# x W1 as plain float32 products, orders and tiles apart, product banks emptied in TensorE's order

## The chip, the cores and the metric

One core of one Trainium2 chip runs the whole program. The metric is the device time in microseconds of one execution; the median of three runs is given. The engines are TensorE (PE in the profile, its weight loads PEld), VectorE (DVE), ScalarE (ACT), GpSimd (POOL) and SyncE (SP); SP, ACT and POOL also issue transfers (DMA).

## The reference

Four graph layers over N = 10000 nodes with 512 features and E = 5000 edges, each followed by a residual and a layer norm:

```
x = layernorm(x + L0(x))   # two GCN convolutions: h = x @ W1 (512 -> 256), scaled, gathered, summed by dst; then W2
x = layernorm(x + L1(x))   # two relational layers; their weights: w = einsum('rb,bio->rio', att, basis), 30 bases of 512x512
x = layernorm(x + L2(x))   # attention over edges
x = layernorm(x + L3(x))   # mean aggregation, two dense products, silu
```

All arrays are float32. Only three things matter here: the first product h = x @ W1, scaled by node (`dinv`); the mixing of the 30 bases into the relational weights for both layers; and the ordering of the edges by destination (D) and by type and source (S), which all later layers gather and scatter by.

## The kernel before

The program has two blocks. `prepare` (lines 35 to 682) orders the edges, mixes the bases, and makes h. The block of layers follows when every engine and transfer of `prepare` has ended. The change is in `prepare` alone.

**Three streams in `prepare`.** (a) *Mixes*: 2 x 32 loads of 960 KB of bases by SP into two buffers (line 682; load k waits until product k - 2 is done), four column-tiled float32 products into one bank (`mix`, line 534), a copy out by ScalarE (`keep_mix`, line 436), and after every second one four stores that ScalarE itself issues. Mix k also waits for the copy of mix k - 1. (b) *Tiles*: 79 tiles of 128 nodes. POOL loads x into four buffers (`load_x`) and stores h (`store_h`); TensorE turns a tile with four transposes into one bank (`turn`, line 544); ScalarE writes its high part as float32r (`take_high`), VectorE its low part by a subtraction (`take_low`, line 197); TensorE makes three products for each of four slices of 128 features, high x high, high x low, low x high (`dense`, line 552); ScalarE scales the result into the h tile (`scale_h`). (c) *Orders*: VectorE makes one-hot tables of the edges, TensorE counts, prefixes, looks up and reorders with small products (`count`, `look_up`, `order`).

**What sets their order.** It is written out by hand in each engine's queue. TensorE does 10 mixes early (`MIX_D` = 5 ahead of the count of S, 5 behind), then prefix and table products, then 40 steps of lookup: even steps take a tile, odd ones a mix. Then `tiles_until` runs tiles, and `mixes_by(c)` says how many mixes are done by tile c: one a tile during the lookups, then two for three tiles until all 64 are done, at tile 69. TensorE stops at three places for VectorE's operands: for the ordering of D, for that of S, and for the sorted ids. Where these lie among the tiles is recorded while VectorE's queue is written (`tiles_at`), because VectorE's queue has its `take_low` steps at fixed places between the steps of the orders (`tiles(1)`).

In ScalarE's queue, step c of the tiles is: scale h of tile c - 2, take the high part of tile c, then copy the banks of the mixes of the step. On TensorE the product of tile c - 1 waits until h of tile c - 2 is scaled, since there is one bank for h. POOL loads x tile c and stores h tile c - 4 alternately. When VectorE has the transposed ids, POOL stores them, waits for that, and broadcasts them to all partitions (`spread_ids`), all in the queue of the x tiles. VectorE then compares neighbours (`same_run`, line 418).

W1 is loaded into the space of the h tiles and split into `W1_hi` (ScalarE, line 467) and `W1_lo` (VectorE, line 300).

Of the kernel before, what the change touches and what calls it, by code (L numbers as in the profile page):

```python
# [17 lines left out]
MIX_D, MIX_PLACE = 5, 10  # L18
# [16 lines left out]
def prepare(nc, persist, src, dst, edge_type, edge_weight, mixed_w, att, basis, x, W1, h_rows):  # L35
# [14 lines left out]
    with ctx:  # L50
# [80 lines left out]
        xT_hi, xT_lo = sb("xT1_hi", [128, 2, DM], F32R), sb("xT1_lo", [128, 2, DM], F32R)  # L131
        W1_hi, W1_lo = sb("W1_hi", [128, 4, DH], F32R), sb("W1_lo", [128, 4, DH], F32R)
# [27 lines left out]
        W1_loaded, W1_high = sem("W1_loaded"), sem("W1_high")  # L160
        x_loaded = [sem(f"x_loaded{s}") for s in range(4)]
        h_stored = [sem(f"h_stored{s}") for s in range(4)]
        x_turned, x_high, x_split, h_done, h_scaled = (sem(n) for n in ("x_turned", "x_high", "x_split", "h_done", "h_scaled"))
        mark, tiles_at = {}, {}

        def mixes_by(c):

            if c < ET // 2:
                return MIX_PLACE + c + 1
            return min(2 * CHUNKS, MIX_PLACE + ET // 2 + (2 * (c + 1 - ET // 2) + 2) // 3)  # L170
# [7 lines left out]
        def _(dve):  # L178
# [17 lines left out]

            def take_low(c):

                dve.wait_ge(x_high, c + 1)
                nc.vector.tensor_tensor(xT_lo[:, c % 2, :], ps_xT[:, :], xT_hi[:, c % 2, :].bitcast(F32), ALU.subtract).then_inc(x_split, 1)  # L200

            def tiles(count):
                for _ in range(count):
                    take_low(at[0])
                    at[0] += 1
# [93 lines left out]
            dve.wait_ge(W1_high, 1)  # L299
            mark["W1 split"] = link(nc.vector.tensor_tensor(W1_lo[:, :, :], h_tiles[:, :, :], W1_hi[:, :, :].bitcast(F32), ALU.subtract))  # L300
# [27 lines left out]
            at = [0]  # L328
            for t in range(ET):
                halve(t)  # L330
                rest(t)
                if t:
                    pick(t - 1)
                    tiles(t % 2)
# [3 lines left out]
            for n, d in enumerate("DS"):  # L338

                link(nc.vector.tensor_tensor(  # L340
                    same[:, :, :], key_bc[d][0:EP, 0:EDGES].rearrange("p (t q) -> p t q", q=EP),
                    edge[:, n, :].unsqueeze(2).broadcast_to([EP, ET, EP]), ALU.is_equal))
                tiles(1)
                link(nc.vector.tensor_tensor(same[:, :, :], same[:, :, :],
                                             earlier[0:EP, 0:EP].unsqueeze(1).broadcast_to([EP, ET, EP]), ALU.mult))
                tiles(1)
                link(nc.vector.reduce_sum(in_tile[d][:, :], same[:, :, :], AX.X))
                tiles(1)

            for d in "DS":  # L350
                link(nc.vector.tensor_tensor(rank_i[:, :], found[d][:, :], in_tile[d][:, :], ALU.add))
                link(nc.vector.tensor_scalar(rank_p[:, 0, :], rank_i[:, :], 127, None, ALU.bitwise_and))
                link(nc.vector.tensor_scalar(rank_p[:, 1, :], rank_i[:, :], 7, None, ALU.logical_shift_right))
                link(nc.vector.tensor_copy(rank_f[:, :, :], rank_p[:, :, :]))
                link(nc.vector.tensor_tensor(
                    oh_pl[d][:, :, :], iota[0:EP, 0:128].unsqueeze(1).broadcast_to([EP, ET, 128]),
                    rank_f[:, 0, :].unsqueeze(2).broadcast_to([EP, ET, 128]), ALU.is_equal))
                tiles(1)
                link(nc.vector.tensor_tensor(
                    oh_ph[:, :, :], iota[0:EP, 0:S_TILES].unsqueeze(1).broadcast_to([EP, ET, S_TILES]),  # L360
                    rank_f[:, 1, :].unsqueeze(2).broadcast_to([EP, ET, S_TILES]), ALU.is_equal))

                link(nc.vector.tensor_scalar(value[:, 0, :], edge[:, 0 if d == "D" else 1, :], 1.0, None, ALU.add))
                link(nc.vector.tensor_scalar(value[:, 1, :], edge[:, 3 if d == "D" else 0, :], 1.0, None, ALU.add))
                for n in range(2):
                    split([v_part[:, m, n, :] for m in range(2)], None, value[:, n, :])
                tiles(1)
                for m in range(2):
                    for n in range(2):
                        step = link(nc.vector.tensor_tensor(  # L370
                            wide[d][m][:, :, n, :], oh_ph[:, :, :],
                            v_part[:, m, n, :].unsqueeze(2).broadcast_to([EP, ET, S_TILES]), ALU.mult))
                    tiles(1)
                if d == "D":
                    for m in range(3):
                        step = link(nc.vector.tensor_tensor(
                            wide["D"][m][:, :, 2, :] if m < 2 else wide_rest, oh_ph[:, :, :],
                            w_part[:, m, :].unsqueeze(2).broadcast_to([EP, ET, S_TILES]), ALU.mult))
                mark["ordering operands " + d], tiles_at["ordering operands " + d] = step, at[0]
                tiles(1)  # L380

            tiles(2)
            for d in "DS":
                dve.wait_ge(pe_steps, ORDER_D if d == "D" else ORDER_S)
                values = 3 if d == "D" else 2
                source = ps_sort if d == "D" else ps_tot
                mark["sorted " + d] = link(nc.vector.tensor_copy(
                    sorted_f[d][:, 0:values, :], source[:, 0:values * S_TILES].rearrange("p (a c) -> p a c", a=values)))
                tiles_at["sorted " + d] = at[0]
                count = tag[d].tiles  # L390
                link(nc.vector.tensor_scalar(tag[d].gather[:, :], sorted_f[d][:, 1, 0:count], -1.0, 0.0, ALU.add, ALU.max))
                if d == "D":
                    link(nc.vector.tensor_scalar(P.receivers[:, :], sorted_f[d][:, 0, 0:count], -1.0, 0.0, ALU.add, ALU.max))
                    link(nc.vector.tensor_copy(P.weights[:, :], sorted_f[d][:, 2, 0:count]))
                tiles(1)
# [4 lines left out]
            tiles_at["transposed"] = at[0]  # L400
            tiles(1)
# [10 lines left out]
            tiles(3)  # L412
            dve.wait_ge(flags_loaded, 32)
            for d in "DS":
                m = tag[d].tiles * 128
                ids = ids_f[d]
                tiles(1)
                link(nc.vector.tensor_tensor(tag[d].same_run[:, 0:m], ids[:, 1:m + 1], ids[:, 0:m], ALU.is_equal))
                link(nc.vector.memset(tag[d].same_run[:, m:m + 1], 0.0))
            tiles(NODE_STEPS - at[0])  # L420

        @block.scalar
        def _(act):
# [26 lines left out]
            def take_high(c):  # L450
                act.wait_ge(x_turned, c + 1)
                if c >= 2:
                    act.wait_ge(h_done, c - 1)
                nc.scalar.activation(xT_hi[:, c % 2, :], ps_xT[:, :], ACT.Copy).then_inc(x_high, 1)  # L454
# [8 lines left out]
            for k in range(MIX_PLACE):  # L463
                keep_mix(k)
                if k == MIX_PLACE - 2:
                    act.wait_ge(W1_loaded, 16)
                    nc.scalar.activation(W1_hi[:, :, :], h_tiles[:, :, :], ACT.Copy).then_inc(W1_high, 1)
            act.wait_ge(dve_steps, mark["node columns"])
            for c in range(NODE_STEPS):
                if c >= 2:  # L470
                    scale_h(c - 2)
                take_high(c)
                for k in range(mixes_by(c - 1), mixes_by(c)):
                    keep_mix(k)
            for c in range(NODE_STEPS - 2, NODE_STEPS):
                scale_h(c)
# [4 lines left out]
        def _(pool):  # L481
# [23 lines left out]
            def spread_ids():  # L505

                pool.wait_ge(dve_steps, mark["transposed"])
                for d in "DS":
                    pool.dma_start(seg_dram[d][1:].rearrange("(h l) -> h l", l=128), idsT[d][0:tag[d].tiles, :])\
                        .then_inc(stored, 16)  # L510
                    pool.dma_start(seg_dram[d][0:1].rearrange("(a n) -> a n", a=1), minus7[:, :]).then_inc(stored, 16)
                pool.wait_ge(stored, 4 * 16)
# [9 lines left out]
            pool.dma_start(h_tiles[:, :, :], W1.rearrange("(k p) n -> p k n", p=128)).then_inc(W1_loaded, 16)  # L522
            for c in range(4, NODE_STEPS + 4):
# [3 lines left out]
                if c == tiles_at["transposed"] + 2:  # L527
                    spread_ids()
# [4 lines left out]
        def _(pe):  # L533
# [10 lines left out]
            def turn(c):  # L544
                pe.wait_ge(x_loaded[c % 4], 16 * (c // 4 + 1))
                if c:
                    pe.wait_ge(x_split, c)
# [4 lines left out]
            def dense(c):  # L552
                pe.wait_ge(x_split, c + 1)
                if c:
                    pe.wait_ge(h_scaled, c)
                for k in range(DM // 128):
                    cut = slice(k * 128, (k + 1) * 128)
                    nc.tensor.matmul(ps_h[:, 0:DH], xT_hi[:, c % 2, cut], W1_hi[:, k, :], start=k == 0, stop=False)
                    nc.tensor.matmul(ps_h[:, 0:DH], xT_hi[:, c % 2, cut], W1_lo[:, k, :], start=False, stop=False)
                    last = nc.tensor.matmul(ps_h[:, 0:DH], xT_lo[:, c % 2, cut], W1_hi[:, k, :], start=False, stop=k == 3)  # L560
# [40 lines left out]
            for k in range(MIX_D, MIX_PLACE):  # L601
# [6 lines left out]

            pe.wait_ge(dve_steps, mark["node tables"])
# [20 lines left out]

            pe.wait_ge(dve_steps, mark["node columns"])
            for t in range(ET):
                look_up(t)
                count_on(t)
# [6 lines left out]
            for d in "DS":  # L641
                tiles_until(tiles_at["ordering operands " + d])
# [16 lines left out]
            tiles_until(tiles_at["sorted S"])  # L659
# [1185 lines left out]
```

## Time and profile before

| | us |
|---|---|
| median of 3 runs (3013.62 to 3019.57) | 3014.91 |
| profiled execution | 3017.31 |
| its span | 3015.5 |
| last store of h issued in the profile | 522.8 |
| first instruction of the block of layers | 531.8 |
| TensorE busy over the span | 2261.7 (75%) |
| VectorE busy | 1962.1 (65%) |
| ScalarE busy | 1185.9 (39%) |
| GpSimd busy | 1152.6 (38%) |
| mean transfer rate | 187 GB/s |

The profile is one execution. Times count from the start of the span. PEclk is the clock granted to TensorE as a share of full speed (2.4 GHz; half of it is 1.2). The DMA share is the mean busy share of the 16 transfer engines. A row of a timeline gives start and duration in us, the engine, the line, the operation, what it writes and reads, the count of merged instructions, and in brackets the idle time of the engine ahead of it and what ended that. A row of waits gives who waited for whom: total us, times, longest. A float32 product that isn't a transpose shows as two matmul instructions.

### The profile page before, as it was taken

The page shows a single profiled execution, that of the slowest core. Times are in us where ns is not written, and L with a number is a line of the kernel's source. Part 1 is how long each engine was busy: PE and PEld are TensorE (multiplying, and loading weights), DVE is VectorE, ACT ScalarE, POOL GpSimd, SP SyncE. Part 2 cuts the span into 40 slices and gives each one's busy share as a digit, 9 for nine tenths or more (in the row PEclk, how much of TensorE's full clock was granted, in tenths as well). Part 3 has the DMA queues.
Part 4 walks back from the last instruction along what each step waited for, and adds up shares of the span by engine and source line. Part 5 has one row for each costly group of instructions (what it writes and reads, how often), then busy time and mean ns, then how long its engine had stood idle before and what let it go on. Part 6 is the DMA issues. An engine that isn't in the chain of part 4 may idle for free. (4 is left out here: it accounts for less than half of the span.)

```text
span 3015.5 us, 48301 instructions
## 1 busy us (share of the span) xinstructions
PE 2261.7 (75%) x11650; PEld 1784.1 (59%) x11650; DVE 1962.1 (65%) x4350; ACT 1185.9 (39%) x2202; POOL 1152.6 (38%) x1338
## 2 busy tenths in 40 slices
PE   5676567601799998989979979999808900499998
PEld 2355455300488886867768868888606700387886
DVE  7457221467677776868756654444598977666887
ACT  0222123401577776545545541111102233335776
POOL 3111122566655553767711122222000067433665
PEclk9797789555699999999989989999958955699999
DMA  7896787676566665787867762222104489645887
GB/s 217 205 249 170 221 232 195 201 219 198 176 201 200 202 198 190 145 143 144 143 221 245 244 223 87 90 85 83 38 0 133 136 314 353 241 164 192 276 267 228
DMA packets 278610, 562.98 MB, mean 187 GB/s; under 512 B 41862, under 2 KB 84490, under 8 KB 270202
## 3 DMA queue, kind: packets, MB, share of 16 engines
q1 hardware_dynamic: 210714, 398.06, 41.9%
q0 software_dynamic: 63152, 158.25, 21.0%
q10 hardware_dynamic: 4656, 5.64, 0.7%
q8 instruction: 38, 0.62, 0.1%
q14 instruction: 50, 0.41, 0.0%
HBM read 395.21 MB, written 193.51 MB: 195 GB/s over the span
## 5 line engine op out<-in xcount | busy, mean ns | idle before, releaser
L1231 PE MATMUL pM<-w_hi,xT_hi 128*128 128x512 f32 (+1 forms) x1766 | 739.4, 419 | 2.6 <-DVE xT_lo L1531 1.9
L1234 PE MATMUL pM<-w_hi,xT_lo 128*128 128x512 f32 (+1 forms) x1766 | 697.8, 395 | 0.0
L1233 PE MATMUL pM<-w_lo,xT_hi 128*128 128x512 f32 (+1 forms) x1766 | 696.2, 394 | 0.0
L1124 POOL DMA_INDIRECT rows<-rows_r,last_D x316 | 343.3, 1086 | 429.9 <-DMA rows_r<-rows 341.4
L1234 PEld LDWEIGHTS pM<-w_hi,xT_lo 128*128 128x128 f32 x1766 | 334.8, 190 | 79.6
L1231 PEld LDWEIGHTS pM<-w_hi,xT_hi 128*128 128x128 f32 x1766 | 336.0, 190 | 63.2 <-DVE xT_lo L1531 4.1
L1233 PEld LDWEIGHTS pM<-w_lo,xT_hi 128*128 128x128 f32 x1766 | 337.3, 191 | 58.1
L1194 POOL TENSOR_TENSOR rstd<-ve,half 128x1 f32<-128x1 f32 x316 | 206.6, 654 | 351.5 <-DVE ve L1628 350.3
L1219 PE MATMUL pT<-ident,rows 128*128 128x128 f32 x1112 | 164.5, 278 | 233.7 <-DMA rows<-rows_x,gather_D 186.9
L1462 ACT ACTIVATE rows<-y,nb,rstd 128x512 f32<-128x512 f32 x316 | 254.4, 806 | 122.4 <-DMA rows_x<-rows 63.4
L1219 PEld LDWEIGHTS pT<-ident,rows 128*128 128x128 f32 x1112 | 137.6, 143 | 266.8 <-issue 235.0
L1219 PE MATMUL pT<-ident,y 128*128 128x128 f32 x656 | 134.6, 325 | 213.7 <-ACT y L1427 209.8
L1558 DVE TENSOR_TENSOR_SCAN scan<-same_run_D,scan,pT 128x128 f32<-128x128 f32 (+1 forms) x468 | 190.6, 463 | 84.2 <-PE pT L1219 82.3
L1379 ACT ACTIVATE xT_hi<-pT 128x512 fp32r<-128x512 f32 (+1 forms) x237 | 124.8, 527 | 294.4 <-PE pT L1219 294.4
L1219 PEld LDWEIGHTS pT<-ident,y 128*128 128x128 f32 x656 | 85.0, 160 | 252.9 <-issue 201.3
L1379 ACT ACTIVATE xT_hi<-scan 128x512 fp32r<-128x512 f32 x164 | 103.6, 632 | 314.5 <-PE pM L1234 292.6
L1617 DVE BATCH_NORM_STATS2 stats<-y 128x6 f32<-128x512 f32 x316 | 218.1, 690 | 0.2
L1124 POOL DMA_INDIRECT rows<-rows_x,gather_D x80 | 87.2, 1089 | 320.1 <-PE pT L1219 294.9
L1231 PE MATMUL pM<-w_hi,rT_hi 128*128 128x512 f32 x476 | 186.7, 392 | 0.0
L1234 PE MATMUL pM<-w_hi,rT_lo 128*128 128x512 f32 x476 | 186.1, 391 | 0.0
L1233 PE MATMUL pM<-w_lo,rT_hi 128*128 128x512 f32 x476 | 185.2, 389 | 0.0
L200 DVE TENSOR_TENSOR xT_lo<-ps_xT,xT_hi 128x512 fp32r<-128x512 f32 x79 | 54.6, 691 | 192.4 <-ACT xT_hi L454 191.9
(295 smaller groups left out, 4456.3 us busy)
## 6 DMA issues: line engine op xcount, KB each, us to landing
rows<-rows_x SPq DMA_DIRECT2D x316, 256.0 KB, 3.8
bases<-in_L_gnn_basis_dram SPq DMA_DIRECT2D x64, 960.0 KB, 9.4
rows_x<-rows SPq DMA_DIRECT2D x237, 256.0 KB
rows_r<-rows SPq DMA_DIRECT2D x80, 256.0 KB
low_bc<-in_x_dram POOLq DMA_DIRECT2D x79, 256.0 KB, 7.5
rows<-in_x_dram SPq DMA_DIRECT2D x79, 256.0 KB, 2.8
rows_a<-rows SPq DMA_DIRECT2D x79, 256.0 KB, 2.7
rows<-rows_a SPq DMA_DIRECT2D x79, 256.0 KB, 2.7
```

What stands on the lines that cost most here:

```text
L200: nc.vector.tensor_tensor(xT_lo[:, c % 2, :], ps_xT[:, :], xT_hi[:, c % 2, :].bitcast(F32), ALU.subtract).then_inc(x_split, 1)
L1124: pool.indirect_dma_start(out=tile[:, ring.slot(p, step), 0:width], out_offset=None, in_=source, in_offset=bass.IndirectOffsetOnAxis(ap=ta ...
L1194: nc.gpsimd.tensor_tensor(rstd[:, s:s + 1], ve[:, s:s + 1], half[:, 0:1], ALU.pow).then_inc(rstd_ready.sem, 1)
L1219: last = nc.tensor.transpose(pT[:, s, k * 128:(k + 1) * 128], tile[:, k * 128:(k + 1) * 128], P.ident[:, :])
L1231: nc.tensor.matmul(dst[:, 0:width], hi[:, at], high_w(k), start=begin and k == 0, stop=False, skip_group_check=not begin)
L1233: nc.tensor.matmul(dst[:, 0:width], hi[:, at], low_w(k), start=False, stop=False, skip_group_check=not begin)
L1234: last = nc.tensor.matmul(dst[:, 0:width], lo[:, at], high_w(k), start=False, stop=k == k_tiles - 1, skip_group_check=not begin)
L1379: nc.scalar.activation(xT_hi[:, s2, 0:width], source, ACT.Relu if p == "N5" else ACT.Copy).then_inc(high.sem, 1)
L1462: nc.scalar.activation(outs[:, stored.slot(p, step), :], y[:, s, :], ACT.Identity, scale=rstd[:, s:s + 1], bias=nb[:, s:s + 1]).then_inc(f ...
L1558: last = nc.vector.tensor_tensor_scan(scan[:, s2, k * 128:(k + 1) * 128], side.same_run[:, bass.ds(step.number(0, 128), 128)], pT[:, s2, k ...
L1617: nc.vector.bn_stats(stats[:, s, :], y[:, s, :]).then_inc(bn_done.sem, 1)
```

## The change

1. `dense` makes four plain float32 products per tile, from one float32 x tile (`xT`) and W1 as loaded (`W1_sb`, a buffer of its own). High and low parts are gone, for x on ScalarE and VectorE, and for W1.
2. VectorE's queue holds orders only; no step of the tiles stands between them. The places where TensorE takes up the ordering operands and the ids are constants: tile 34 (D), 42 (S), 48 (ids).
3. 12 mixes instead of 10 are done ahead of the lookups: one between prefix and table products, one ahead of the first lookup. After the lookups the other 32 are spread evenly over the 59 tiles that remain.
4. ScalarE's step c is: copy the turned tile c, scale h of tile c - 1, then copy the banks.
5. POOL stores the ids at step 52 and broadcasts them at step 54, with x loads and h stores between. The count after the last lookup step is left out.

```diff
-MIX_D, MIX_PLACE = 5, 10
+MIX_D, MIX_S, MIX_PLACE = 5, 10, 12
+TILES_BY = {"D": 34, "S": 42, "ids": 48}
...
-            return min(2 * CHUNKS, MIX_PLACE + ET // 2 + (2 * (c + 1 - ET // 2) + 2) // 3)
+            return MIX_PLACE + ET // 2 + (c + 1 - ET // 2) * (2 * CHUNKS - MIX_PLACE - ET // 2) // (NODE_STEPS - ET // 2)
...
-            def take_low(c):
-
-                dve.wait_ge(x_high, c + 1)
-                nc.vector.tensor_tensor(xT_lo[:, c % 2, :], ps_xT[:, :], xT_hi[:, c % 2, :].bitcast(F32), ALU.subtract).then_inc(x_split, 1)
...
-                    tiles(t % 2)
...
-                tiles(1)
...
-            def take_high(c):
+            def keep_x(c):
                 act.wait_ge(x_turned, c + 1)
                 if c >= 2:
                     act.wait_ge(h_done, c - 1)
-                nc.scalar.activation(xT_hi[:, c % 2, :], ps_xT[:, :], ACT.Copy).then_inc(x_high, 1)
+                nc.scalar.activation(xT[:, c % 2, :], ps_xT[:, :], ACT.Copy).then_inc(x_kept, 1)
...
             for c in range(NODE_STEPS):
-                if c >= 2:
-                    scale_h(c - 2)
-                take_high(c)
+                keep_x(c)
+                if c >= 1:
+                    scale_h(c - 1)
                 for k in range(mixes_by(c - 1), mixes_by(c)):
                     keep_mix(k)
...
-                if c == tiles_at["transposed"] + 2:
+                if c == TILES_BY["ids"] + 4:
+                    store_ids()
+                if c == TILES_BY["ids"] + 6:
                     spread_ids()
...
             def dense(c):
-                pe.wait_ge(x_split, c + 1)
+                pe.wait_ge(x_kept, c + 1)
                 if c:
                     pe.wait_ge(h_scaled, c)
+                else:
+                    pe.wait_ge(W1_loaded, 16)
                 for k in range(DM // 128):
-                    cut = slice(k * 128, (k + 1) * 128)
-                    nc.tensor.matmul(ps_h[:, 0:DH], xT_hi[:, c % 2, cut], W1_hi[:, k, :], start=k == 0, stop=False)
-                    nc.tensor.matmul(ps_h[:, 0:DH], xT_hi[:, c % 2, cut], W1_lo[:, k, :], start=False, stop=False)
-                    last = nc.tensor.matmul(ps_h[:, 0:DH], xT_lo[:, c % 2, cut], W1_hi[:, k, :], start=False, stop=k == 3)
+                    last = nc.tensor.matmul(ps_h[:, 0:DH], xT[:, c % 2, k * 128:(k + 1) * 128], W1_sb[:, k, :],
+                                            start=k == 0, stop=k == DM // 128 - 1)
...
+            mix(MIX_S)
             pe.wait_ge(dve_steps, mark["node tables"])
...
+            mix(MIX_S + 1)
             pe.wait_ge(dve_steps, mark["node columns"])
...
-                tiles_until(tiles_at["ordering operands " + d])
+                tiles_until(TILES_BY[d])
                 pe.wait_ge(dve_steps, mark["ordering operands " + d])
```

## Rows read from the trace of the kernel before

**Rows 1.** Busy by stretch: PE, PEld, DVE, ACT, POOL (instructions); PEclk, DMA share, GB/s.
```profile
90.00:106.00 16.00, 6.31 (x24) 4.14 (x25) 7.62 (x29) 1.85 (x3) 0.00 (x0) 0.50 0.61 145
106.00:112.00 6.00, 5.52 (x33) 3.27 (x32) 3.59 (x15) 1.19 (x2) 0.54 (x1) 0.51 0.23 64
112.00:155.00 43.00, 32.16 (x290) 22.52 (x288) 24.71 (x105) 12.45 (x25) 7.52 (x14) 1.00 0.96 246
155.00:215.00 60.00, 46.25 (x378) 33.58 (x378) 32.33 (x139) 16.07 (x32) 11.82 (x22) 0.91 0.97 252
215.00:274.00 59.00, 35.31 (x224) 24.92 (x224) 55.63 (x37) 14.94 (x29) 11.82 (x22) 0.87 0.89 232
274.00:292.00 18.00, 16.13 (x129) 12.97 (x130) 0.28 (x2) 0.60 (x1) 0.00 (x0) 0.50 0.04 17
292.00:312.00 20.00, 13.87 (x98) 10.19 (x98) 19.45 (x21) 5.75 (x11) 4.30 (x8) 0.93 0.75 192
312.00:324.00 12.00, 10.70 (x84) 7.32 (x84) 0.57 (x1) 0.47 (x1) 1.07 (x2) 0.64 0.37 114
324.00:359.00 35.00, 26.58 (x181) 19.14 (x179) 8.41 (x23) 11.13 (x22) 10.69 (x20) 0.91 0.79 209
359.00:381.00 22.00, 1.02 (x5) 1.02 (x6) 0.00 (x0) 0.22 (x1) 1.07 (x2) 0.55 0.99 327
381.00:400.00 19.00, 12.98 (x83) 10.23 (x83) 13.95 (x8) 5.17 (x11) 4.29 (x8) 0.86 0.71 195
400.00:500.00 100.00, 73.53 (x501) 53.31 (x501) 16.16 (x24) 32.12 (x63) 24.12 (x45) 0.92 0.91 239
500.00:523.00 23.00, 19.58 (x149) 17.52 (x148) 5.98 (x9) 9.21 (x18) 8.36 (x17) 1.00 0.41 126
```

**Rows 2.** Timeline of TensorE at the prefix products.
```profile
93.85 1.16 PE L604 MATMUL ps_tot<-total,below 128*128 128x237 f32 x2
94.80 1.00 PE L605 MATMUL ps_tot<-runsum,ones 128*128 128x237 f32 x2
95.59 0.43 PE L606 MATMUL ps_sort<-runsum,ones 128*128 128x1 f32 x2
```

**Rows 3.** Timeline of TensorE: one mix, and one late tile.
```profile
495.58 1.07 PE L540 MATMUL ps_mix<-bases,factors 120*32 120x512 f32 x8
...
511.01 0.36 PE L558 MATMUL ps_h<-W_hi,xT_hi 128*128 128x256 f32 x1 [0.22 <-ACT low_bc L461]
...
512.52 0.60 PE L549 MATMUL ps_xT<-ident,low_bc 128*128 128x128 f32 x4
513.34 0.36 PE L558 MATMUL ps_h<-W_hi,xT_hi 128*128 128x256 f32 x1 [0.22 <-ACT low_bc L461]
```

**Rows 4.** Groups of VectorE's instructions, 215 to 274: busy, mean ns, idle before.
```profile
L200 DVE TENSOR_TENSOR xT_lo<-ps_xT,xT_hi 128x512 fp32r<-128x512 f32 x10 | 6.9, 692 | 2.9 <-ACT xT_hi L454 2.6
```

**Rows 5.** Timeline of VectorE: first and last order of D.
```profile
215.24 5.37 DVE L340 TENSOR_TENSOR same_or_place<-key_bc_D,edge 125x5000 bf16<-125x5000 int32 x1
...
272.36 1.91 DVE L376 TENSOR_TENSOR key_bc_S<-oh_ph,w_part 125x1680 bf16<-125x1680 bf16 x1
```

**Rows 6.** Timeline of ScalarE at the last bank.
```profile
496.71 0.60 ACT L442 ACTIVATE mixed<-ps_mix 128x512 f32<-128x512 f32 x1 [2.38 <-PE ps_mix L540]
497.34 1.32 ACTq L448 DMA_DIRECT2D rows_mixed<-mixed  x4
498.76 0.47 ACT L461 ACTIVATE low_bc<-ps_h,dinv 128x256 f32<-128x256 f32 x1 [1.46 <-issue]
```

**Rows 7.** Waits from 400 to 500.
```profile
PE ps_h L558 <- ACT low_bc L461: 23.1, 18, 2.9
```

**Rows 8.** Waits from 274 to 400.
```profile
PE ps_xT L549 <- DMA low_bc<-in_x_dram: 23.4, 1, 23.4
```

**Rows 9.** x loads by issue, 155 to 215, then 215 to 274: count, KB, us to landing.
```profile
low_bc<-in_x_dram POOLq DMA_DIRECT2D x11, 256.0 KB, 9.1
...
low_bc<-in_x_dram POOLq DMA_DIRECT2D x11, 256.0 KB, 6.0
```

## What is predicted for the time after

> **What bounds the kernel now.** I read the page's slices first, for where the preparation ends (the change touches only this stage) and that its transfers are busy with breaks. Then the busy time by stretch over the preparation [rows 1]: the column to look at is the DMA share. It is 0.96 and 0.97 from 112 to 215 us, while the lookups run, so there the transfers are the bound (246 to 252 GB/s), and TensorE with 46.25 of 60 us has room. Elsewhere they stand still. Idle transfer time is width x (1 - share), stretch by stretch: 6.2 (90 to 106), 4.6 (106 to 112), 1.7, 1.8, 6.5 (215 to 274), 17.3 (274 to 292), 5.0, 7.6 (312 to 324), 7.3, 0.2, 5.5 (381 to 400), 9.0 (400 to 500), 13.6 (500 to 523): 86.3 us idle, 346.7 us busy out of 433. The change moves the same bytes (it loads x, W1 and the bases once, as before), so the 346.7 us stay, and the question is how much of the 86.3 goes.
>
> The reasons for the idle time come from the waits and the timelines. From 215 to 274 VectorE is busy 55.63 of 59 us [rows 1]: each x tile needs a 0.69 us subtraction there [rows 4], queued behind orders of up to 5.4 us, and TensorE can't turn the next tile before. From 274 to 292 TensorE does the ordering products of D with all buffers already full, so nothing is loaded (share 0.04). From 500 to 523 no bases are left, only x tiles at 2.33 us each [rows 3]. In ScalarE's queue a scaling of h stands behind the copy of a product bank and, every second time, four DMA issues of 1.32 us [rows 6]; TensorE waited 23.1 us for it between 400 and 500 [rows 7].
>
> **The parts of the change.** *Plain float32 products.* Per tile twelve matmuls go and four come. The twelve take 512.52 - 511.01 = 1.51 us at the full level [rows 3]. A plain float32 product of 256 columns onto 128x128 weights is not in the trace; the nearest are products of 237 columns at the half level (1.2 GHz): start to start 0.79 us (94.80 to 95.59), and 0.95 for the one ahead of it [rows 1, 2]. Scaled by 256/237 and halved for the full level: 0.43 to 0.51 each, four 1.71 to 2.05 us. So TensorE pays 0.20 to 0.54 us more for a tile; I take 0.25, nearer the second, streaming product. A tile without a bank then has a period of 2.33 + 0.25 = 2.58 us at the full level, one with a bank at most 1.07 more [rows 3], and with 32 banks over 59 tiles the mean is 2.58 + 0.54 x 1.07 = 3.16 (3.45 at the upper bound). In the lookups 11 tiles cost 11 x 0.25 = 3 us (6 at the upper bound), which come on top of 46.25 in 60: hidden by the transfers.
>
> *VectorE.* 79 subtractions, W1's subtraction and every wait on tiles go. The orders of D take, from 215.24 to 274.27, 59.0 us, of which 6.9 are subtractions and 2.9 waits [rows 4, 5]: 49 us alone. TensorE asks for them after 14 tiles. A tile moves 0.393 MB of x and h and 0.54 x 1.05 MB of basis and mixed weights, 0.96 MB, which at 252 GB/s is 3.82 us: 14 take 53 us. So the 49 us are hidden, by 4 us only; what is late next is a transfer.
>
> *Mixes spread evenly.* 2 of the 64 move ahead of the lookups, behind the prefix products and before "node columns". Queued behind them on TensorE are the products for the tables and the first lookup. Between 90 and 112 transfers idle 10.8 us, mostly because both basis buffers are full: two buffers emptied there let two loads of 0.98 MB (3.9 us each) start earlier. I count 5.8 saved; bounds 0 (the loads come late and the lookups start late by as much) and 7.8. The other 32 reach to the last tile, so the stretch of 23 us at share 0.41 goes: its x tiles are now among loads that fill the queues. Left at the end is one tile, its store and the last bank, which I put at 5 us of idle time.
>
> *ACT in TensorE's order.* h is scaled before the bank of the same step is emptied, so the wait of [rows 7] goes; W1's copy on ScalarE goes too. I cost this at nothing by itself: it is what makes share 0.95 possible where 400 to 500 shows 0.91.
>
> *POOL.* The id store moves two steps ahead of the broadcast, so POOL doesn't sit on it. The broadcast itself (5.4 MB) stays, and x tiles stay queued behind it: TensorE will again stand some 20 us (23.4 us before [rows 8]), but transfers run at share 0.99 then [rows 1], so it costs only the restart.
>
> **The sum.** Idle time after the change, stretch by stretch: start 5.0; lookups 3.5 as now; ordering products of D 9 (they keep TensorE 16 us; before, buffers were full and 17.3 were lost; when transfers are the bound the buffers, 3 MB or 12 us, are partly empty; bounds 4 and 17, I take the middle); those of S 4 (of 7.6); restart after the broadcast 3 (of 5.5); tail 5; and 5% of the 220 us that remain, 11. Together 40. 86 - 40 = 46 us gained, the last store near 477 instead of 523. The profiled execution took 3017.3 (span 3015.5): 2971. The median of the runs shown is 2.4 lower, so I predict 2969. TensorE's own count from 214 to the end: 59 x 3.16 at a granted clock of 0.92 are 203 us, plus 16 and 11 for the ordering products and 21 for the broadcast: 251, against 263 from the transfers. The cover is 12 us; at the upper bound (3.45) the count is 269, which leaves 40 us of the gain.
>
> **Rivals.** (1) *The clock falls and TensorE becomes the bound.* If it ran at the half level through the tile loop, 59 x 6.3 + 48 = 420 us from 214: the last store at 634, 111 us later, 3126. It decides from the mean granted clock at which the 261 us before (523 - 214 - 48) are used up: 3.16 x 59 / 261 = 0.71. For it: waiting stretches show 0.50 to 0.64. Against: all stretches of tiles show 0.86 to 1.00 with TensorE busy 60 to 85% [rows 1], and the change makes it busier. 0.05.
>
> (2) *TensorE and transfers bound each other by turns*: both counts lie within 12 us, and two chains that near seldom overlap fully. Then half to two thirds of the gain goes: 15 to 30 us, 2985 to 3000. 0.17.
>
> (3) *The holes close nearly all*: idle 20 instead of 40, since ordering products find empty buffers. 66 us, 2949. 0.12.
>
> (4) *x starves behind VectorE.* POOL issues the x loads, and VectorE's orders, now without breaks, could hold up what POOL writes for them. If no x came while they run, 49 us for D and 17 for S would stand against 46: 66 - 46 = 20 us slower, 3035. Against it: between 215 and 274, VectorE busy 94%, x loads landed in 6.0 us, sooner than the 9.1 between 155 and 215 [rows 9]. 0.02. (The Trainium skill, "SBUF — State Buffer", section "SBUF: two separate sides", states this: while VectorE runs an operation in a two-port mode, GpSimd can't write descriptors and its transfers look blocked. By that rule the time would be this rival's; the landing times of the trace don't show it.)
>
> (5) *It doesn't do what it says*: the evenly spread banks make TensorE wait for bases at other places, and the sum stays where it was, within 6 us. 0.04.
>
> **The numbers.** The forecast has 0.60, with its own range 2955 to 2985. Faster by over 0.2% (6 us, what a measurement of this kernel tells from no change): 0.60 + 0.17 + 0.12 = 0.89; within it 0.04; slower 0.07. For 8 in 10 the range takes in most of (2) and (3): 2946 to 2996.
>
> **What would show it.** Right: from 112 to the last store a DMA share of 0.93 or more outside the ordering products; four matmuls of 256 columns per tile at 0.43 us from start to start; no wait of TensorE for ScalarE's scaling of over 0.5 us a tile; the ordering products of D starting without a wait for VectorE; idle of 9 us in them. Wrong: a granted clock below 0.85 in the tile loop; TensorE busy over 90% there with a share below 0.90; a wait for "ordering operands"; x loads landing in over 15 us outside the broadcast; lookups over 116 us. If the last store still lies near 523, the idle time moved and didn't go.

## The result, and the profile after

The median went from 3014.64 to 2968.68 us (four runs each): ratio 0.9844, 95% interval 0.9827 to 0.9861, 46.0 us faster. The profiled execution took 2965.26 us (span 2963.5), 3.4 below its median; before's was above its own, so the two profiles differ by 52 us and the medians by 46. The last store of h is issued at 475.8 us, at 522.8 before, so 47 us go in the preparation. The layers behind it didn't change: from their first instruction (531.8 before, 483.1 now) to the end of the span they take 2483.7 and 2480.4 us.

Busy time by stretch of the changed kernel, columns as in [rows 1]:

```profile
90.00:106.00 16.00, 10.36 (x43) 4.81 (x44) 6.39 (x28) 1.79 (x3) 0.00 (x0) 0.50 0.89 209
112.00:155.00 43.00, 33.40 (x247) 22.89 (x245) 18.69 (x95) 12.59 (x23) 8.62 (x16) 0.96 0.97 245
155.00:216.00 61.00, 47.19 (x345) 33.23 (x342) 25.47 (x126) 17.99 (x33) 10.77 (x20) 0.94 0.97 248
216.00:268.00 52.00, 41.87 (x231) 27.95 (x230) 50.87 (x33) 18.80 (x36) 15.08 (x28) 0.97 0.97 257
268.00:285.00 17.00, 14.90 (x126) 10.86 (x125) 16.35 (x13) 0.48 (x1) 1.08 (x2) 0.71 0.52 133
285.00:309.00 24.00, 22.34 (x127) 15.34 (x127) 0.84 (x4) 10.03 (x19) 7.54 (x14) 0.99 0.80 213
309.00:321.00 12.00, 10.51 (x85) 6.85 (x84) 0.00 (x0) 0.47 (x1) 1.08 (x2) 0.66 0.66 187
321.00:345.00 24.00, 21.66 (x115) 14.04 (x114) 0.66 (x3) 8.46 (x16) 6.46 (x12) 0.89 0.77 209
360.00:386.00 26.00, 5.75 (x33) 3.87 (x33) 0.61 (x1) 2.63 (x5) 4.84 (x9) 0.71 1.00 322
386.00:400.00 14.00, 13.39 (x63) 8.98 (x64) 10.76 (x4) 4.79 (x9) 3.24 (x6) 0.81 0.60 162
400.00:471.00 71.00, 59.58 (x328) 39.22 (x327) 0.00 (x0) 26.82 (x51) 19.95 (x37) 0.98 0.98 269
```

Read the DMA share: 0.97 and 0.98 wherever tiles flow, and four holes: D's ordering products (268 to 285), the 24 us behind them, S's (309 to 321) with what follows, and the restart at 386. Width x (1 - share) up to the last store adds up to some 41 us, where [rows 1] had 86. (Not shown: 106 to 112, 345 to 360 and 471 to 475.8, which have 4 us of it.) A profile is one execution: that of the run called after_again below issues its last store at 481.8 and adds up to 46.

What TensorE waits for in the tiles, 216 to 530, before and after (by line: busy, mean ns | idle before, by releaser):

```profile
L558 PE MATMUL ps_h<-W_hi,xT_hi 128*128 128x256 f32 x240 | 79.9, 333 | 46.5 <-ACT low_bc L461 46.4
L549 PE MATMUL ps_xT<-ident,low_bc 128*128 128x128 f32 x236 | 42.6, 310 | 39.8 <-DMA low_bc<-in_x_dram 25.3 <-DVE xT_lo L200 14.4
L540 PE MATMUL ps_mix<-bases,factors 120*32 120x512 f32 x280 | 38.1, 617 | 2.0 <-DMA bases<-in_L_gnn_basis_dram 2.0
```
```profile
L531 PE MATMUL ps_h<-W_sb,xT 128*128 128x256 f32 x480 | 120.6, 397 | 1.3 <-ACT low_bc L432 1.3
L521 PE MATMUL ps_xT<-ident,low_bc 128*128 128x128 f32 x236 | 39.8, 293 | 39.7 <-DMA low_bc<-in_x_dram 35.7 <-ACT xT L425 4.1
L512 PE MATMUL ps_mix<-bases,factors 120*32 120x512 f32 x264 | 36.2, 622 | 7.1 <-DMA bases<-in_L_gnn_basis_dram 7.1
```

Before, TensorE waited 46.4 us for ScalarE's scaling and 14.4 for VectorE. Both are gone: of 48 us of waiting that remain in these lines, 43 are for transfers. (A plain product shows as two records.)

### The profile page after: what moved, and what is told of

Read it like the earlier page. It is cut to its first block and busy times, and to the rows that moved or that the text cites. A ratio compares the mean times of both kernels' runs of the same rounds, so it can differ in the third digit from the quotient of the medians.

```text
span 2963.5 us, 47567 instructions
## 1 busy us (share of the span) xinstructions
PE 2263.8 (76%) x11332; PEld 1764.6 (60%) x11332; DVE 1910.1 (64%) x4270; ACT 1189.9 (40%) x2201; POOL 1160.4 (39%) x1338
## 5 line engine op out<-in xcount | busy, mean ns | idle before, releaser
L531 PE MATMUL ps_h<-W_sb,xT 128*128 128x256 f32 x632 | 159.0, 397 | 1.3 <-ACT low_bc L432 1.3
## 6 DMA issues: line engine op xcount, KB each, us to landing
bases<-in_L_gnn_basis_dram SPq DMA_DIRECT2D x64, 960.0 KB, 10.3
```

The costliest lines, as they stand in the source:

```text
L531: last = nc.tensor.matmul(ps_h[:, 0:DH], xT[:, c % 2, k * 128:(k + 1) * 128], W1_sb[:, k, :], start=k == 0, stop=k == DM // 128 - 1)
```

## The experiments

Each was timed against the kernel before on the chip that it ran on. "Slower than the change" and "faster than the change" below are the difference of two ratios, times 3013 us: that of the run, less 0.9845, which the changed kernel gave when it was run again (0.9826 to 0.9864). It ran beside the part done alone, the written-out products and the broadcast in pieces; the others ran on another chip, so for them the two ratios come from two chips. The intervals make such a difference uncertain by some 7 us. The code is shortened: `...` and comments stand for what is left out. Part 5 of the change, POOL's order, was not undone by itself.

> The changed kernel as it is, beside the others on this chip, so that they can be compared with it: 0.984 of the kernel before.

**The parts undone one at a time.** First ScalarE's order:

```
 for c in range(NODE_STEPS):
+    if c >= 2:
+        scale_h(c - 2)
     keep_x(c)
-    if c >= 1:
-        scale_h(c - 1)
```


> The changed kernel with ScalarE's old order (h of the tile before last scaled first, then x kept, then the bank emptied). Theory: by itself it only lets TensorE wait for ScalarE again; the share of 0.97 in the tile loop goes back towards 0.91 to 0.93, 4% of 220 us or 9 us slower (bounds 4 and 13): 2973 to 2982. TensorE's waits for ScalarE rise from 1.3 us to over 30 us. Rival (with the transfers as the bound TensorE's waits are hidden): waits rise as much, time within 3 us of the changed kernel.

Ratio 0.9987 (0.9975 to 1.0): 43 us slower than the change, nearly the whole gain. The theory had the sign, but 43 lies far outside its bounds of 4 and 13; its rival, no difference, fell too. TensorE's waits in this run, and two stretches of tiles by the columns of [rows 1]:

```profile
L532 PE MATMUL ps_h<-W_sb,xT 128*128 128x256 f32 x488 | 142.6, 443 | 52.4 <-ACT low_bc L432 52.4
L522 PE MATMUL ps_xT<-ident,low_bc 128*128 128x128 f32 x236 | 40.1, 296 | 14.3 <-DMA low_bc<-in_x_dram 14.3
```
```profile
216.00:268.00 52.00, 41.95 (x201) 28.41 (x202) 49.81 (x35) 15.85 (x31) 13.81 (x26) 0.90 0.85 230
471.00:490.00 19.00, 15.48 (x74) 10.49 (x73) 0.00 (x0) 6.10 (x12) 4.75 (x9) 0.90 0.87 237
```

It waits for ScalarE again, and for x only once, behind the broadcast: from the end of the lookups on, TensorE's chain is slower than the transfers. Idle transfer time by stretch: 13.5 us from 112 to D's products (4.7 in the change), 11.6 in them (7.9), 8.8 behind them (4.9), 7.1 in S's (3.9), 39.8 from there to the last store (17.0). So 32 of the 42 us more lie in the two stretches that are mostly tiles, where the share fell to 0.85 and 0.87, below the 0.91 to 0.93 that the theory took; 11 lie in the stops and behind D's, which also cost more, as they would if the buffers are full whenever TensorE stops. How much of the lower share is the wait itself, and how much the lower granted clock beside it (0.90, in the change 0.97 and 0.98), the run doesn't separate.

Then VectorE, tied to the tiles by a copy of one column at the old places:

```
+def tiles_to(end):   # between VectorE's orders, as tiles() was
+    dve.wait_ge(x_kept, c + 1)
+    nc.vector.tensor_copy(tie[:, c:c + 1], xT[:, c % 2, 0:1]).then_inc(x_tied, 1)
 turn(c), dense(c):
-    pe.wait_ge(x_kept, ...)
+    pe.wait_ge(x_tied, ...)
```


> The changed kernel with VectorE tied to the tiles again: at the old places among its orders it copies one element per partition of the kept x tile, and TensorE turns the next tile and multiplies this one only after that copy. The 0.69 us subtractions stay away, so only the tie is tried. Theory: tiles wait behind orders of up to 5.4 us; the idle time of 216 to 268 rises from 1.6 to about 6.5 us, that of the ordering products of D from 8 towards 17: 14 us slower than the changed kernel (bounds 8 and 20), 2977 to 2989. Rival (the gain came from VectorE's and TensorE's shorter work, not from the tie): within 3 us.

Ratio 0.9920 (0.9905 to 0.9935): 23 us slower than the change, at the theory's upper bound of 20 within the uncertainty; the rival fell. The place differs from the theory: from 112 to D's products the transfers idle 18.9 us (4.7 in the change), but D's products idle 8.6, not towards 17. TensorE waits 47.0 us for the tie:

```profile
L544 PE MATMUL ps_xT<-ident,low_bc 128*128 128x128 f32 x240 | 41.3, 298 | 61.4 <-DVE tie L204 47.0 <-DMA low_bc<-in_x_dram 14.2
```

Then the old spacing of the banks, and no banks ahead of the lookups:

```
-return MIX_PLACE + ET // 2 + (c + 1 - ET // 2) * (...) // (NODE_STEPS - ET // 2)
+return min(2 * CHUNKS, MIX_PLACE + ET // 2 + (2 * (c + 1 - ET // 2) + 2) // 3)
```


> The changed kernel with the product banks bunched again (two in three tiles until none is left, as before), all else as changed. Theory (transfers are the bound, the gain is idle transfer time removed): the banks end 11 tiles early; 11 tiles of 0.39 MB at about 2.6 us each load the transfers at a share of about 0.6, so 29 us x 0.4 = 12 us idle, against 4 now: 8 to 14 us slower than the changed kernel (2977 to 2983). Rival (the gain is in cheaper arithmetic on TensorE, VectorE and ScalarE): the same number of products, so within 3 us of the changed kernel.


```
-MIX_D, MIX_S, MIX_PLACE = 5, 10, 12
+MIX_D, MIX_S, MIX_PLACE = 5, 10, 10      # and no mix(MIX_S), mix(MIX_S + 1)
```


> The changed kernel with 10 instead of 12 product banks ahead of the lookups, the other 34 spread evenly over the last 59 tiles. Theory: the start of the stage idles again, 10.8 instead of 2.2 us between 90 and 112: 5 to 9 us slower than the changed kernel. Rival (the loads only move, the lookups or the end set the time): within 3 us.

Bunched: 0.9937 (0.9924 to 0.995), 28 us slower than the change, twice what was expected. The tail has its part (share 0.47 from 471 to 490, and 0.18 from there to 500): 18 us idle, 14 more than in the change, the upper bound of what was expected. Where the rest comes from isn't shown. TensorE also waits for bases in the dense part (216 to 530):

```profile
L512 PE MATMUL ps_mix<-bases,factors 120*32 120x512 f32 x264 | 39.3, 670 | 31.1 <-DMA bases<-in_L_gnn_basis_dram 31.0
```

The transfers stand at a share of 0.97 to 0.99 in its tiles (112 to 283, 345 to 405), so it is not shown that this wait costs time.

No early banks: 0.9892 (0.9877 to 0.9906), 14 us slower; 90 to 112 idles 10.3 us in place of 2.2, and the other 6 lie within the uncertainty.

**One part done alone**, in the kernel before:

```
 for c in range(NODE_STEPS):
-    if c >= 2:
-        scale_h(c - 2)
     take_high(c)
+    if c >= 1:
+        scale_h(c - 1)
```


> The kernel before with ScalarE's new order alone (x kept first, then h of the last tile scaled, then the bank emptied); twelve products, VectorE's subtractions between its orders and the bunched banks stay. Undone in the changed kernel this order cost 0.0143 of the time, 43 us. Theory (the parts need each other: each undone part lets TensorE's chain of waits be the slowest again, so every one alone brings little): 5 to 20 us faster than the kernel before. Rival (ScalarE's order is the change, the rest is beside it): 35 to 45 us faster than the kernel before.

Ratio 0.9988 (0.9978 to 0.9999): 3.6 us faster (0.3 to 6.6), at or under the theory's lower bound of 5, where undoing the same edit costs 43. The waits show why:

```profile
L557 PE MATMUL ps_h<-W_hi,xT_hi 128*128 128x256 f32 x241 | 79.7, 331 | 2.1 <-ACT low_bc L461 2.0
L548 PE MATMUL ps_xT<-ident,low_bc 128*128 128x128 f32 x236 | 42.4, 308 | 59.4 <-DVE xT_lo L200 34.8 <-DMA low_bc<-in_x_dram 24.5
L539 PE MATMUL ps_mix<-bases,factors 120*32 120x512 f32 x280 | 41.7, 671 | 28.8 <-DMA bases<-in_L_gnn_basis_dram 28.8
```

46.4 us of waiting for ScalarE became 2.0, VectorE's 14.4 became 34.8 and the bases' 2.0 became 28.8: the wait moved to the next in line, and the rival fell. The four costs of undoing add up to 108 us for a gain of 46, so they are no shares of it.

**TensorE's work and the bytes.**

```
+for _ in range(2):                       # products twice
     for k in range(DM // 128): ... W1_sb
```


> The changed kernel with the four plain float32 products of every tile done twice (the second set starts its sums anew). TensorE gets 79 x 1.82 us = 144 us more. Theory (the products are hidden under the transfers with a margin of some 15 to 25 us from 214 on, and 20 to 30 us in the lookups): 59 x 1.82 = 107 us less that margin, plus up to 10 us in the lookups: 85 to 105 us slower than the changed kernel, with TensorE then the bound (busy over 90% in the tile loop) and the transfers' share near 0.7. Rival (TensorE is already the bound): the whole 144 us.


```
+for m in range(3):                       # twelve float32r products, each of the rounded x and W1; the low parts are left out
     nc.tensor.matmul(ps_h[:, 0:DH], xT (float32r), W1_r[:, k, :], ...)
```


> The changed kernel with twelve float32r products a tile, as many as before, in place of the four plain ones; all twelve take the rounded x and W1, so the low parts are left out of the result. TensorE then needs 1.51 instead of 1.82 us a tile. Theory: the arithmetic on TensorE is hidden, so the form of the products is worth little: 0 to 4 us faster than the changed kernel, out of restarts after TensorE's stops. Rival (TensorE sets the pace): 0.31 x 59 = 18 us faster. Rival (fewer products gave the gain): 20 us or more slower.


```
 def store_h(c):
+    pool.dma_start(more[:, c % 4, :], rows_of(x, c)[:, 0:DH])...
```


> The changed kernel with an extra load of half an x tile (128 x 256 float32, 0.131 MB) with every store of h, into buffers that nobody reads: 79 x 0.131 = 10.4 MB more. Theory (transfers are the bound): at 252 GB/s 41 us more, less what falls into the idle time beside the ordering products: 28 to 41 us slower than the changed kernel. Rival (TensorE's chain sets the time, transfers have slack): under 10 us.

Products twice: 1.0106 (1.0091 to 1.0122), 79 us slower than the change: 65 of the 144 (79 x 1.82) are hidden. TensorE is now the bound:

```profile
216.00:290.00 74.00, 72.01 (x402) 53.90 (x394) 65.29 (x66) 20.92 (x39) 16.11 (x30) 1.00 0.78 206
```

Twelve products: 0.9844 (0.9829 to 0.9859), no difference: the form of the products is worth nothing here. More bytes: 0.9934 (0.9918 to 0.9949), 27 us slower, at the theory's lower bound of 28, with the share at 0.98 from 112 to 285. The rivals of all three runs fell. So the transfers set the pace outside the stops, as predicted.

**The stops themselves.** In the changed kernel the first and last 8 of the 40 columns of D's and S's ordering products are written out, and the 24 between them are a loop on TensorE, three passes of 8 columns whose addresses come from the loop's register. The products were first written out and cut into pieces between tiles, then only written out:

```
-over_columns(pe, order).then_inc(pe_steps, 1)
+for m in range(5):                       # in pieces
+    for t in range(8 * m, 8 * m + 8): last = order(t, t == 0, t == ET - 1)
+    tiles_until(TILES_BY[d] + m + 1)     # but behind the last piece
```


> The changed kernel with the ordering products of D and of S cut into five pieces of eight columns each, with a tile between pieces. Nothing is left out. Theory: the idle transfer time of D's products (8 us), of S's (4 us) and of the restarts behind them (4.8 and 5.5 us) is 22 us; pieces of 3 us fall within what the buffers hold, so 10 to 20 us faster than the changed kernel. Rival (TensorE's count is as near as the transfers', so it becomes the bound): 0 to 6 us faster.


```
-over_columns(pe, order).then_inc(pe_steps, 1)
+for t in range(ET):                      # written out, no tiles between
+    last = order(t, t == 0, t == ET - 1)
```


> The changed kernel with the 40 columns of the ordering products of D and S written out one after the other in place of the loop, not cut up by tiles. In the loop six products took 1.04 us, written out 24 took 1.1 us. Theory (it was the loop that made the stop long and the clock fall): D takes 5.5 us in place of 16.2 and S 3.5 in place of 11.4, which the buffers cover; 15 to 24 us faster than the changed kernel, as much as with the tiles between the pieces. Rival (the tiles between the pieces made the 22 us gain): 0 to 8 us faster than the changed kernel.

In pieces 0.9766 (0.9753 to 0.978), 24 us faster than the change, at the theory's upper bound of 20 within the uncertainty. Written out alone 0.9758 (0.9741 to 0.9776; median 2943.62 us), 26 us faster than the change. So it was the loop that made the stop dear; the tiles between the pieces add nothing that these runs can tell. TensorE in D's products, first from the loop of the changed kernel, then written out:

```profile
270.40 0.21 PE L625 MATMUL ps_sort<-key_bc_D,same_or_place 125*128 x1
270.52 0.23 PE L627 MATMUL ps_sort<-key_bc_D,same_or_place 125*128 x1
270.67 0.19 PE L630 MATMUL ps_sort<-key_bc_S,same_or_place 125*128 x1
270.92 0.22 PE L625 MATMUL ps_sort<-key_bc_D,same_or_place 125*128 x1
```
```profile
271.35 0.21 PE L625 MATMUL ps_sort<-key_bc_D,same_or_place 125*128 125x126 bf16 x1
271.40 0.22 PE L627 MATMUL ps_sort<-key_bc_D,same_or_place 125*128 125x126 bf16 x1
271.46 0.18 PE L630 MATMUL ps_sort<-key_bc_S,same_or_place 125*128 125x42 bf16 x1
271.48 0.21 PE L625 MATMUL ps_sort<-key_bc_D,same_or_place 125*128 125x126 bf16 x1
```

Look at the start times: three products in 0.52 us in the loop, in 0.13 written out, with the granted clock at 1.00 (2.4 GHz) in both stretches. (The durations overlap and hide it.) The changed kernel shows the same in itself: its first 8 columns, written out, take 1.1 us (268.73 to 269.81), the 24 of the loop 13.0. Nor is it the clock, which in the loop read 1.00 up to 275 us and 0.50 (1.2 GHz) from 279 on: at 0.50 a column (three products) in the loop still takes 0.49 us, and one of the last 8, written out, 0.25:

```profile
279.16 0.26 PE L625 MATMUL ps_sort<-key_bc_D,same_or_place 125*128 x1
...
279.65 0.26 PE L625 MATMUL ps_sort<-key_bc_D,same_or_place 125*128 x1
...
282.82 0.28 PE L625 MATMUL ps_sort<-key_bc_D,same_or_place 125*128 125x126 bf16 x1
...
283.07 0.28 PE L625 MATMUL ps_sort<-key_bc_D,same_or_place 125*128 125x126 bf16 x1
```

Written out, D takes 5.7 us in place of 16.2, and the share stays at 0.97 and the granted clock at 1.00 in it:

```profile
271.20:276.90 5.70, 5.70 (x123) 5.70 (x124) 5.56 (x5) 0.00 (x0) 0.96 (x2) 1.00 0.97 243
```

What in the loop takes the time (the address from a register, or other work of the loop) was not tried apart.

Last, the broadcast of the ids in eight pieces, on top of the ordering products in pieces:

```
-pool.dma_start(ids_f[d][:, 0:m], seg_dram[d].partition_broadcast(128))
+pool.dma_start(ids_f[d][at:at + 32, 0:m], seg_dram[d].partition_broadcast(32))   # at = 0, 32, 64, 96
```


> The changed kernel with the ordering products in pieces between tiles, and the broadcast of the ids in eight pieces of 32 partitions (0.65 or 0.69 MB each), one with each of eight tiles, in place of two whole ones at one tile. Nothing is left out. Theory: TensorE no longer stands 20 us for x tiles behind the broadcast, and the 5.6 us of idle transfers at the restart go: 3 to 8 us faster than with the pieces of the ordering products alone, 25 to 30 us faster than the changed kernel. Rival (the broadcast kept the transfers busy at a share of 1.0 and the small loads behind it paid for themselves): within 3 us of the pieces alone, or slower.

Ratio 0.9837 (0.9818 to 0.9856): 21 us slower than with the ordering products in pieces alone, so the theory fell and its rival held. The idle time is not longer (19.6 us up to the last store, against 20.1), but the busy time grew from 346 to 364 us. The queue that carries the broadcast, beside x tiles and stores of h (packets, MB, share): first the changed kernel with the broadcast whole (360 to 386), then in pieces (350 to 410), last the changed kernel with x tiles and stores alone (216 to 268):

```profile
q0 software_dynamic: 623, 6.41, 71.9%
```
```profile
q0 software_dynamic: 1429, 8.11, 60.5%
```
```profile
q0 software_dynamic: 1695, 5.22, 35.6%
```

6.41 MB in 0.719 x 26 us is 343 GB/s while busy, 8.11 MB in 0.605 x 60 us is 223. The 5.22 MB of tiles and stores alone moved at 282, so that there are more of them beside the pieces doesn't explain the 223. A share of 1.0 says that the engines are occupied, not that they move much. (The Trainium skill, "SBUF — State Buffer", section "Door 1: The DMA port swizzle", maps partitions to 16 ports, of which 32 neighbouring partitions reach 8; the run agrees in direction. Pieces by columns, which would tell it apart from other causes, were not tried.)

## Why the prediction was right, by its steps

- *Transfers are the bound, 346.7 us of busy time stay, 40 idle*: 345 and 41, in the second profile 346 and 46. Twelve products and the additional bytes bear it out.
- *The terms of the 40* were less right than their sum, and that it fits to 1 us is in part luck. Start 2.2 (predicted 5.0), lookups 3.1 (3.5), D's products 8 (9), S's 4 (4), tail 4 (5) are near. The restarts were under-counted: 4.8 us behind D, 5.5 behind S and 5.6 behind the broadcast, where only 3 for the last was counted; after a stop TensorE is busy 90% and more (285 to 309, 321 to 345, 386 to 400), so it sets the pace there, not the transfers. The other tiles idle 2 to 3%, not 5. The errors cancel.
- *Float32 products at 0.43 to 0.51 us*: four take 1.82 us (426.50 to 428.32), 0.455 each, inside the range. A tile costs 0.31 us more than the twelve's 1.51, where 0.25 was taken:

```profile
426.50 1.89 PE L531 MATMUL ps_h<-W_sb,xT 128*128 128x256 f32 x8
428.32 1.07 PE L512 MATMUL ps_mix<-bases,factors 120*32 120x512 f32 x8
```

- *VectorE's orders of D, 49 us, covered by 14 tiles of 53*: 50.6 us (216.65 to 267.28), and the tiles ended at 268.7. Held, with a margin of about 1 us; in the version with written-out products TensorE already waits 0.9 us for them.

```profile
216.65 5.37 DVE L326 TENSOR_TENSOR same_or_place<-key_bc_D,edge 125x5000 bf16<-125x5000 int32 x1
...
265.37 1.91 DVE L356 TENSOR_TENSOR key_bc_S<-oh_ph,w_part 125x1680 bf16<-125x1680 bf16 x1
```

- *Two early banks save 5.8*, at most 7.8: the start's idle time fell by 8.6, over the bound.
- *ScalarE's order costs nothing and allows the share of 0.95 where 0.91 stood*: true, but 4% of 220 us is 9, and undoing it costs 43, with shares of 0.85 and 0.87 in the tiles. This was the step mis-sized most: not what the change gained, but what it hung on.
- *TensorE's cover of 12 us* was counted too small. With the products twice, the time from the end of the lookups to the last store grew from 259 us (216.6 to 475.8) to 327 (228.5 to 555.2), for 59 x 1.82 = 107 us more work: some 40 were hidden. The count took a clock of 0.92; the stretches of tiles from 216 on show 0.97, 0.99, 0.89, 1.00 and 0.98.
- *x starves behind VectorE*: x loads land in 8.9 us while VectorE is busy 50.87 of 52 us, and 9.0 in the stretch before, against 6.0 and 9.1 in [rows 9]. The rule of the Trainium skill that the prediction names there doesn't show in this run either; which of VectorE's orders run in the mode that it speaks of, no row tells.

## What to carry over

Where several waits guard one loop, removing one can merely uncover the next, as ScalarE's order alone did here. So price an edit by what remains beside it: neither its cost when undone nor its gain alone is its share. A stop of the engine that empties the buffers costs more when that engine is late: the 16 us of D's products left the transfers idle for 15.4 us in the kernel before (274.3 to 290.3, share 0.04), 11.6 with ScalarE's old order and 7.9 in the change. Before a hole is filled with other work, look at the start times inside it: the work itself may be slow.

## What was not expected of the hardware

Products in a loop, addressed by its register, started 0.17 us apart, the same ones written out 0.045, at the same granted clock. With the broadcast to 128 partitions its queue moved 343 GB/s while busy, with pieces of 32 partitions 223.
